# A graph layer and a product-key layer in one kernel: look-ups in groups one, three, four and five of a tile, and three reordered waits

**Profile.** How to read it: one execution, slowest core, us unless ns; L and a number is a source line. 1 busy time by engine, 2 the same in 40 slices (tenths; PEclk the granted TensorE clock), 3 DMA queues, 4 the chain that set the end, 5 groups by cost and what they waited for, 6 DMA issues and landing times.

```text
span 1926.5 us, 26364 instructions
## 1 busy us (share of the span) xinstructions
PE 1716.5 (89%) x5204; PEld 790.3 (41%) x5204; DVE 1432.0 (74%) x3470; ACT 1086.6 (56%) x1769; POOL 1354.1 (70%) x1180
## 2 busy tenths in 40 slices
PE   7889999999999999999759898989798889889787
PEld 3334444444444444444335353534343434444321
DVE  2168888888888888887386878878687868788854
ACT  2179999999999999999313333333333333333322
POOL 2068888888888888886147577777676777677775
PEclk9989999999999999999879999989898989899899
DMA  8378898888888888887359799999998999899997
GB/s 304 125 199 198 200 215 181 168 169 168 169 169 169 169 170 168 169 170 147 55 220 407 287 400 371 393 358 409 354 401 305 391 376 393 316 388 353 382 403 308
DMA packets 176171, 515.11 MB, mean 267 GB/s; under 512 B 22112, under 2 KB 33247, under 8 KB 176065
## 3 DMA queue, kind: packets, MB, share of 16 engines
q0 software_dynamic: 144992, 473.51, 79.1%
q1 hardware_dynamic: 28656, 36.13, 5.5%
q10 hardware_dynamic: 2416, 4.46, 0.6%
HBM read 453.77 MB, written 60.23 MB: 267 GB/s over the span
## 4 chain that ended last, share of the span: by engine, by line
PE 52%; DVE 15%; issue 13%; ACT 8%; DMA 4%; POOL 2%; DVEq 0%; ACTq 0%; POOLq 0%; SPq 0%
PE bank L969 18%; PE bank L1209 16%; ACT wide L1096 5%; PE bank L1202 5%; PE bank L871 5%; PE bank L921 4%; DMA wide<-in_w_du,w 3%; DVE wide L1125 3%; PE bank L1186 3%; DVE wide L1164 3%; POOL wide L564 2%; PE bank L931 2%; DVE wide L847 1%; ACT wide L1107 1%; DVE w L784 1%
## 5 line engine op out<-in xcount | busy, mean ns | idle before, releaser
L564 POOL DMA_INDIRECT wide<-in_w_du,w x620 | 659.6, 1064 | 295.1 <-issue 146.3
L969 PE MATMUL bank<-wide 128*128 128x512 f32 x1240 | 601.0, 630 | 113.7 <-ACT wide L664 110.3
L1209 PE MATMUL bank<-w,wide 128*128 128x512 f32 x1344 | 613.4, 599 | 0.0
L847 DVE SCALAR_TENSOR_TENSOR wide<-wide,w 128x512 f32<-128x512 f32 x620 | 435.8, 749 | 97.8 <-DMA wide<-in_w_du,w 87.9
L664 ACT ACTIVATE wide<-ident,w 128x128 f32<-128x128 f32 x640 | 237.4, 399 | 463.2 <-DVE wide L847 456.0
L969 PEld LDWEIGHTS bank<-wide 128*128 128x128 f32 x1240 | 235.2, 199 | 439.7 <-issue 219.5
L1209 PEld LDWEIGHTS bank<-w,wide 128*128 128x128 f32 x1344 | 242.3, 190 | 303.4 <-issue 303.2
L1067 POOL DMA_INDIRECT agg_d<-wide x168 | 287.2, 1709 | 67.1 <-issue 25.6
L1053 POOL DMA_INDIRECT wide<-P_d,wide x168 | 199.9, 1190 | 113.7 <-DVE wide L1139 63.2
L1164 DVE SCALAR_TENSOR_TENSOR wide<-wide 128x1024 f32<-128x1024 f32 (+1 forms) x172 | 206.6, 1201 | 62.1 <-ACT wide L1096 61.7
L1093 ACT ACTIVATE wide<-wide 128x1024 f32<-128x1024 f32 (+1 forms) x172 | 177.2, 1030 | 79.4 <-DVE wide L1125 72.9
(11 more groups left out here) (108 smaller groups left out, 1387.2 us busy)
## 6 DMA issues: line engine op xcount, KB each, us to landing
wide<-in_w_du,w POOLq DMA_INDIRECT x620, 6.8
agg_d<-wide POOLq DMA_DIRECT2D x22, 256.0 KB, 10.6
wide<-in_ea_t SPq DMA_DIRECT2D x84, 64.0 KB, 3.4
wide<-in_x SPq DMA_DIRECT2D x20, 256.0 KB, 6.8
wide<-agg_d SPq DMA_DIRECT2D x20, 256.0 KB, 7.3
wide<-P_d,wide POOLq DMA_INDIRECT x168, 4.4
wide<-Q_d,wide POOLq DMA_INDIRECT x168, 4.0
agg_d<-wide POOLq DMA_INDIRECT x168, 5.1
```

Of the source, the lines that this page charges most:

```text
L564: pool.indirect_dma_start(out=ring[k], out_offset=None, in_=w_du, in_offset=bass.IndirectOffsetOnAxis(ap=idx[:, s, j:j + 1], axis=0), boun ...
L847: dve.scalar_tensor_tensor(junk[:, j % 2, :], ring[j % RING][:, 0:D], prob[:, s, h, k:k + 1], xc[:, s, :], ALU.mult, ALU.mult, accum_out=i ...
L969: pe.matmul(banks[s][0:R, :], dg[:, j % DSLOTS, 0:R], ring[j % RING][:, D:2 * D], start=(j == 0), stop=(j == PICKS - 1)).then_inc(f_pe, 1)
L1209: last = pe.matmul(Wb[t % 2][0:R, :], hT[:, t % 2, k, 0:R], w2[:, k, :], start=(k == 0), stop=(k == KC - 1))
```

**Starting point.**

| what | us |
|---|---|
| median of 3 runs | 1928.33 |
| lowest, highest | 1926.46, 1930.11 |
| the profiled execution's own time | 1928.47 |
| its span in the trace | 1926.5 |
| TensorE (PE) busy | 1716.5 |
| VectorE (DVE) busy | 1432.0 |
| GpSimd (POOL) busy | 1354.1 |
| ScalarE (ACT) busy | 1086.6 |

**Reference program.**

```python
# graph layer, on xn = layernorm(x)
h = mish(concat([xn[src], xn[dst], edge_attr]) @ W1 + b1)
messages = mish(h @ W2 + b2)
agg = segment_sum(messages, dst)
u = mish(concat([xn, agg]) @ W3 + b3)
x = x + layernorm(xn + u @ W4 + b4) * gamma + beta
# product-key layer, on xf = layernorm(x); per node and head
q1, q2 = split(xf @ Wq + bq)
s1, s2 = q1 @ keys1.T, q2 @ keys2.T              # 256 scores each
top 8 of s1, top 8 of s2, top 8 of their 64 sums -> scores, indices
inner = xf . w_down[indices]
x = x + sum(relu(inner) * softmax(scores) * w_up[indices])
```

**Modification.** In the product-key stage the look-ups of heads 0 and 1 move from group 1 to group 0 on TensorE, ScalarE and VectorE, together with the transposes that they need; groups 2, 3 and 4 keep theirs, and group 1 keeps the node products. In groups 0 and 1 four picks instead of two come ahead of the scores, of ScalarE's copies and of the products. In the head the second tile's transposes move behind the first half of the first tile's products. In the passage the first tile's products with the second half of W3 move ahead of the second tile's transposes, and the index copies of the last four edge tiles are made one step earlier.

```diff
@@ head, TensorE
                 for t in range(NT):
-                    if t + 1 < NT:
+                    if 0 < t < NT - 1:
                         turn(t + 1)
...
                     for m in range(2):
                         if t == 0:
+                            if m:
+                                turn(1)
                             pe.wait_ge(c_w1[m], 16)
@@ constants
+        SOON = ET - 4
+        LOOK_AT = {0: 0, 2: 2, 3: 4, 4: 6}
@@ product-key stage, ScalarE
-                        if look and h == 1:
+                        if look and h == 0:
                             transposed(t + 1)
...
-                        for j in range(h * TOPK, h * TOPK + 2):
+                        ahead = 4 if h < 2 else 2
+                        for j in range(h * TOPK, h * TOPK + ahead):
                             diagonal(j)
                         if node and h == 1:
                             node_xn(t + 2)
-                        if look and 1 <= h <= 4:
-                            look_up_head(t + 1, 2 * h - 2)
-                            look_up_head(t + 1, 2 * h - 1)
+                        if look and h in LOOK_AT:
+                            look_up_head(t + 1, LOOK_AT[h])
+                            look_up_head(t + 1, LOOK_AT[h] + 1)
...
-                        for j in range(h * TOPK + 2, (h + 1) * TOPK):
+                        for j in range(h * TOPK + ahead, (h + 1) * TOPK):
                             diagonal(j)
@@ passage, TensorE
                 node_T(0, first)
+                node_w3(0, first)
                 node_T(1, second)
-                node_w3(0, first)
                 node_w3(1, second)
@@ product-key stage, TensorE
-                        if look and h == 1:
+                        if look and h == 0:
                             transposed(t + 1)
...
-                        if look and 2 <= h <= 4:
-                            queries(t + 1, 2 * h - 2)
-                            queries(t + 1, 2 * h - 1)
+                        if look and h in LOOK_AT and h > 0:
+                            queries(t + 1, LOOK_AT[h])
+                            queries(t + 1, LOOK_AT[h] + 1)
                         for j in range(h * TOPK, h * TOPK + 2):
                             weighted(j)
                         if node and h == 1:
                             node_Tx(t + 2)
-                        if look and h == 1:
+                        if look and h == 0:
                             queries(t + 1, 0)
                             queries(t + 1, 1)
+                        ahead = 4 if h < 2 else 2
+                        for j in range(h * TOPK + 2, h * TOPK + ahead):
+                            weighted(j)
                         if node and h == 1:
                             node_w3x(t + 2)
                             node_w3(t + 2)
-                        if look and 1 <= h <= 4:
-                            scores(t + 1, 2 * h - 2)
-                            scores(t + 1, 2 * h - 1)
+                        if look and h in LOOK_AT:
+                            scores(t + 1, LOOK_AT[h])
+                            scores(t + 1, LOOK_AT[h] + 1)
                         if node and h == 4:
                             node_w4(t + 2)
-                        for j in range(h * TOPK + 2, (h + 1) * TOPK):
+                        for j in range(h * TOPK + ahead, (h + 1) * TOPK):
                             weighted(j)
@@ edge stage, VectorE
-                        if c % 2 == 0 and in_range(c - 8, i):
-
-                            t, k = c - 8, (c - 8) % 4
+                        back = 7 if static(i) and c - 7 >= SOON else 8
+                        if c % 2 == back % 2 and in_range(c - back, i) and not (back == 8 and c - 8 >= SOON):
+
+                            t, k = c - back, (c - back) % 4
```

**Estimate beforehand.** No engine alone bounds the look-up tiles: gathers, a full TensorE and VectorE's index arithmetic alternate. Some 22 us (tiles), 2 (head) and 4 (passage) sum to 28 less, 1900 us; with a little off, 1903 us, between 1884 and 1921.

**After the run.** The kernel needs nearly the same time, 0.17% less.

| | before | after |
|---|---|---|
| median of 15 runs, us | 1926.46 | 1922.76 |
| lowest to highest, us | 1922.99 to 1930.34 | 1921.1 to 1928.12 |
| span of the profiled execution, us | 1926.5 | 1923.1 |

The ratio after to before is 0.9983, with a 95% interval of 0.9976 to 0.999. So the change is worth some 3 us, not the 25 that the forecast of 1903 us took off the 1928.33 us it started from.

What follows compares the result with a forecast made beforehand.

Steps and rivals of the forecast that it cites:

- the largest term: Look-up tiles: about 3.3 us leave TensorE's full stretch, half counted after the loop's turn; 2.5 us a tile, some 22 us.
- TensorE mostly waits for gathers: Group before the one with node products: TensorE mostly waits there, so 3.3 us of moved look-up work leave the full stretch.
- VectorE's wait of 8.5 us: Per look-up tile, before a top-8 search waiting for scores; to shrink to what is left of a wait for node sums.
- The loop's turn: In tiles after it, TensorE has a backlog in the first group, so half the gain is counted there.
- The stall in the index arithmetic: Look-up tiles: VectorE's index arithmetic starves TensorE; this wait stays, since the last look-ups keep their place.
- Head and passage: Head: first products no longer behind second tile's transposes, about 2 us; passage: last scatters and first node products, together 4 us.
- The rival named: At the loop's turn VectorE waits for scores behind TensorE's backlog; 1 us or more lost per tile, about 1938 us; slower: 0.08.

**Why the prediction was wrong.**

The prediction was 1903 us, between 1884 and 1921 us, worked out as 25 us off 1928.33 us; measured were 1922.76 against 1926.46 us, a ratio of 0.9983. The kernel is faster by 0.17%, which counts as within 0.2%, the outcome given a chance of 0.08. The direction was right only because of three small edits outside the tiles; the largest term, 2.5 us less in each of nine tiles of the product-key stage, some 22 us, came to nothing: with the three edits alone the kernel took 1924.06 us, a ratio of 0.9986.

**The main cause.** The change moved some 3.3 us of TensorE's look-up work (transposes, queries and scores of two heads) from group 1 of a tile to group 0. TensorE works through its instructions in one order, and that order is nearly full in both groups. A microsecond of its work costs nearly a microsecond in either. Taking 3.43 us of products out of group 1 made each of eight tiles 3.4 us shorter (1897.44 us); adding 3.4 us of products to group 0 of the kernel with the look-ups unmoved made each of nine tiles some 2.7 us longer (1946.37 us). Moving 3.3 us from one group to the other therefore had some 0.7 us a tile to win, not 2.5 us. In the tile at 1260 to 1305 us, the stretch from the first product behind the index arithmetic (VectorE working out which rows to gather) to the end of group 1 took 43.5 us before and 43.9 us after.

**The step that failed** is the claim that in group 0 "TensorE mostly waits for gathers", so that 3.3 us fit there. The chain that ended last has a piece of 9.02 us that belongs to a gather in that group, and I took it for idle time of TensorE. But a chain shows one path backwards, not what the other engines did meanwhile: in those 9 us TensorE was working off the last picks of the group before and the first of group 0, and only the last three picks of group 0 came late, by 1.3 us together. From 1267 us up to those picks its weight loads keep their closest pace, 0.43 us apart on average. Over the nine tiles, group 0 of the kernel before had 4.0 us of such waiting, not 3.3 us in each. The gathers were late, in turn, because GpSimd had stood 4.68 us for a slot of the ring of 24 that gathered rows land in, until TensorE, itself held up by the index arithmetic, took its first picks:

```profile
1265.04 1.46 POOL L564 DMA_INDIRECT wide<-in_w_du,w  x1 [4.68 <-PE bank L969]
```

By the end of group 0 in that tile TensorE has worked off the full ring and just catches up with the gathers; work added there uses up the short wait and then lengthens the tile.

The Trainium skill ("Perfetto Trace Analysis", Identifying the Most-Contended Engine) says that matmul busy time is a bad measure of how close a kernel is to its limit, since matmuls are pipelined, and names the busy share of the weight loads (beside the share of peak FLOPs) instead. The trace agrees that the products' rows hide the waits: in that stretch they show one, of 0.16 us, while the weight loads show each late pick. As a share of the span, though, the loads were busy for 41% only. That is no sign of idle time here, since in picks at their closest pace a load is busy 0.19 us of each 0.43 us, or 44%; so the gaps between the loads, and the runs with work taken out and put in, decide.

**What took the rest.** Four picks come ahead of the later copies and products in groups 0 and 1 now, but not ahead of ScalarE's two copies of transposes, which stay at the head of a group. In the kernel before, both stood at the head of one group and TensorE waited 1.03 us behind them; after, each of the two groups begins with such a wait, of 0.98 us. That uses up what little idle time there was. With these copies put behind the first two diagonals of the group, the kernel with the look-ups moved took 1911.71 us and the one with them unmoved 1913.5 us: some 12 us less each, but the difference of the two is still no more than 2 us. So the extra wait isn't the main cause; it hides at most a small gain. Beside it VectorE's two searches, at the end of group 0, leave it no lead for the next picks; with the searches moved on into group 1 as well, that wait of TensorE was gone in the trace and the time was 1905.18 us. That is 4 us less than with the copies alone, which the intervals don't settle.

**VectorE's wait of 8.5 us** was named as a thing that would shrink. It did before the searches and came back before the node sums, 84.8 us before against 118.9 us after in the stretch from 1000 to 1840 us (60.1 and 58.8 us); its waits for gathers fell from 57.2 to 29.8 us there. The time did not follow either.

**The loop's turn.** Tiles 2 to 7 are three passes of a loop over two tiles; behind a turn, in tiles 4 and 6, the prediction saw a backlog of TensorE in group 0 and counted half. The backlog was there: none of their picks in that group came late in the kernel before. What the move is worth there stays open: from one tile's index arithmetic to the next, the changed kernel's lead over the kernel before changes by at most 0.7 us, and into these two tiles it grows by 0.3 and 0.2 us, but two traces of the same tiles differ by up to 1.9 us.

**The stall in the index arithmetic** was forecast to stay, and did: between 1200 and 1840 us TensorE's longest wait for a pick went from 9.0 to 8.3 us.

**Head and passage** were estimated at 2 and 4 us. Measured are 1.65 us at the first gather and 2.75 us more at the first pick of tile 0, and the kernel with these three edits alone has a ratio of 0.9986 (0.9976 to 0.9996): within the noise they are all of the gain. In the passage, the first use of the node products came 7.1 us earlier, at 939.77 instead of 946.89 us; 2.9 us of that were there before the first sum of the passage. But 3.1 us were lost on the way to the next product's use, 1.7 us of it because the products in between ran partly at a lower clock.

**The rival named** (VectorE standing in group 0 for scores that lie behind TensorE's backlog, 1 us or more lost in each tile, 1938 us) didn't come about as a loss, but a part of its mechanism, VectorE without lead behind the searches, was there: with ScalarE's copies out of the way TensorE still stood 0.45 us before the first pick of group 1.

**What to carry to other kernels.**

A piece of a chain that belongs to a DMA says what the last arrival was, not that the engine behind it stood idle: before filling a supposed gap with moved work, look at that engine's own rows (the weight loads, for TensorE) and add up the gaps. Where several engines form a loop over a ring of buffers, ask which engine's work is paid in full by taking some out in one place and putting some in at another; moving work within that engine's order is worth at most the gaps. What did pay here, some 12 us, was to put a copy that the next products don't need behind the diagonals that they do need.

**What the runs showed of the hardware.**

TensorE's granted clock is part of a passage's time. Before, it was 0.73 of full speed while the 16 records of the node products ran (9.57 us, from 940.72 us), behind waits of 2.54 and 1.59 us; after, with the same products started earlier and in two parts, it was 1.00 for them, and 0.76 from 946 to 953 us, where the next products run behind waits of 1.47 and 0.69 us:

```profile
936.00:946.00 10.00, 7.84 (x20) 1.00 0.00 0
946.00:953.00 7.00, 6.28 (x16) 0.76 0.00 0
```

(the windows' view of the kernel after: stretch, length, TensorE busy with its records, granted clock, share and rate of DMA). So 8 records took 5.40 us (L876) where the same ones took 3.70 us before (L871), a part of them at the lower of the two levels (1.2 instead of 2.4 GHz). The slow stretch did not go away; it fell on other products.

The same shows behind the index arithmetic of a tile. TensorE stood 8.3 us there, and from 1262.0 to 1267.1 us its granted clock was 0.54; the weight loads of the first picks stood 0.85 us apart instead of 0.43 us. In the kernel after, it was 0.53 from 1257.2 to 1262.5 us, behind 8.0 us.
